# Tap blocks of a convolution built on ScalarE instead of streamed, earlier weight loads and four store buffers, in a Mamba-style layer on 8 cores

### What does this kernel compute?

```python
u = _rmsnorm(x, norm1_w)                       # x: layernormed input, [16, 2048, 1024]
uc = conv_general_dilated(u.T, dw_kernel, ...) # depthwise, 4 taps per channel
uc = uc @ pw_w.T + pw_b
xp = einsum('blhd,kd->blhk', uc heads, x_proj_w)   # dt_x, B, C
dt = softplus(einsum('blhr,dr->blhd', dt_x, dt_proj_w) + dt_proj_b)
def step(h, inp):                              # over 2048 time steps, 16 heads x 64 x 48 states
    a_bar = exp(dt_t[..., None] * A)
    h = a_bar * h + (dt_t * u_t)[..., None] * b_t[:, :, None, :]
    y_t = einsum('bhds,bhs->bhd', h, c_t)
y = y @ out_proj_w.T + out_proj_b
x1 = residual + y
s = x1 + (silu(h2 @ gate_w.T) * (h2 @ up_w.T)) @ down_w.T     # h2 = rmsnorm(x1)
g = silu(int8-style quantized linear(x))
out = x_raw + s * g
```

### What does the change do?

The store and reload of the tap blocks is gone, with its SyncE and GpSimd parts. ScalarE writes each 128x128 block as a scaled copy of the identity, 32 activations for each front, into the same two block sets. Weight loads of F and O get due times two steps earlier, and the first four loads of an O phase are issued ahead of that phase's other waits. The dt and dt*u stores use four buffers instead of two.

```diff
     def q_front(q, u):
-        if u == 0:
-            q_taps(q)
-        for o in range(8):
-            yield 46 + o
-            ...
-            q.dma_start(out=sl(kdb, (o % 2) * 512, 512), in_=g_kd[o]
-                        ).then_inc(s["kd_ld%d" % (o % 2)], 16)
         if u == 0:
             q_expand(q)
         for o in range(8):
-            yield 58 + o
+            yield 56 + o
             q_load(q, w0 + o, g_pw[o], 0, 1024)
         for k in range(20):
-            yield 71 + k
+            yield 69 + k
     def q_dt_store(q, u, c, o0, j):
-                    in_=FA(DTS + (j % 2) * 512)
+                    in_=FA(DTS + (j % 4) * 512)
...
-                    in_=BA(DUS + (j % 2) * 512)
+                    in_=BA(DUS + (j % 4) * 512)
     def q_out(q, u):
+        yield -12
+        for o in range(4):
+            q_load(q, w0 + o, g_op[o], 0, 1024)
         yield -8
...
-            yield o - 2
-            q_load(q, w0 + o, g_op[o], 0, 1024)
+            yield o - 4
+            if o >= 4:
+                q_load(q, w0 + o, g_op[o], 0, 1024)
...
-            yield MD + 5 * o // 2 - 6
+            yield MD + 5 * o // 2 - 8
             q_load(q, w0 + 8 + o, g_gu[o], 0, 2048)
...
-            yield DN + 7 * o // 2 - 3
+            yield DN + 7 * o // 2 - 5
             q_load(q, w0 + 24 + 2 * o, g_dn[o], 0, 2048)
             q_load(q, w0 + 25 + 2 * o, g_fq[o], 0, 1024)
-            if o >= 5:
-                q_out_store(q, u, b, t0, o - 5)
+            if o >= 6:
+                q_out_store(q, u, b, t0, o - 6)
     def t_front(t, u):
-            t.wait_ge(s["kd_ld%d" % (o % 2)], 16 * (4 * u + o // 2 + 1))
+            t.wait_ge(s["kd"], 4 * (8 * u + o + 1))
     def a_front(a, u):
+        def taps(o):
+            if o >= 2:
+                a.wait_ge(s["mm"], q0 + 24 + o - 1)
+            for k in range(4):
+                a.activation(out=sl(kdb, (o % 2) * 512 + k * 128, 128),
+                             in_=idf.ap(), func=AF.Copy,
+                             scale=sl(kcol, 4 * o + k, 1)
+                             ).then_inc(s["kd"], 1)
+        for o in range(2):
+            yield 47 + o
+            taps(o)
         yield from xq_evac(3)
         for o in range(8):
             q = q0 + 24 + o
             yield 51 + o
+            if 0 < o < 7:
+                taps(o + 1)
             a.wait_ge(s["mm"], q + 1)
     def v_front(v, u):
-            if j >= 2:
-                v.wait_ge(s["dt_st%d" % (j % 2)], 16 * (n // 2))
-                v.wait_ge(s["du_st%d" % (j % 2)], 16 * (n // 2))
+            if j >= 4:
+                v.wait_ge(s["dt_st%d" % (j % 4)], 16 * (n // 4))
+                v.wait_ge(s["du_st%d" % (j % 4)], 16 * (n // 4))
     def g_expand(g):
-        for o in range(8):
-            if o >= 2:
-                g.wait_ge(s["kd_st%d" % (o % 2)], 16 * (o // 2))
-            g.tensor_tensor(
-                out=sl(kdb, (o % 2) * 512, 512) ...,
-                in0=AP(idf, ...), in1=AP(kcol, 4 * o, ...),
-                op=ALU.mult).then_inc(s["kd"], 1)
         for k in range(8):
             g.wait_ge(s["r_ev"], k + 1)
```

More of the change, by code:

```diff
@@ L75, in build @@
     g_bcw = dint("g_bcw", [12, 128, 1024], BF16)
-    g_kd = dint("g_kd", [8, 128, 512], F32)
     g_dt = dint("g_dt", [NC, DH, H, TN], F32)
@@ L206, in dt_stored @@
     def dt_stored(e, n):
-        for i in range(2):
-            e.wait_ge(s["dt_st%d" % i], 64 * n)
-            e.wait_ge(s["du_st%d" % i], 64 * n)
+        for i in range(4):
+            e.wait_ge(s["dt_st%d" % i], 32 * n)
+            e.wait_ge(s["du_st%d" % i], 32 * n)
     def q_load(q, k, src, c0, n):
@@ L226, in q_setup @@
                     ).then_inc(s["xp_ld"], 16)
-    def q_taps(q):
-        for o in range(8):
-            q.wait_ge(s["kd"], o + 1)
-            q.dma_start(out=g_kd[o], in_=sl(kdb, (o % 2) * 512, 512)
-                        ).then_inc(s["kd_st%d" % (o % 2)], 16)
     def q_expand(q):
@@ L266, in q_front @@
         ph = ("F", u)
+        w0 = W0[ph]
         c, o0 = u // 2, (u % 2) * TS
@@ L311, in q_front @@
         if u == 0:
-            q_taps(q)
+            q_expand(q)
         for o in range(8):
-            yield 46 + o
-            if o >= 2:
[L316 to L319, removed]
-            q.dma_start(out=sl(kdb, (o % 2) * 512, 512), in_=g_kd[o]
-                        ).then_inc(s["kd_ld%d" % (o % 2)], 16)
-        if u == 0:
-            q_expand(q)
-        w0 = W0[ph]
-        for o in range(8):
-            yield 58 + o
+            yield 56 + o
             if u == 0 and o == 0:
@@ L346, in q_dt_store @@
                            [[TN, 128], [1, TS]]),
-                    in_=FA(DTS + (j % 2) * 512)
-                    ).then_inc(s["dt_st%d" % (j % 2)], 16)
+                    in_=FA(DTS + (j % 4) * 512)
+                    ).then_inc(s["dt_st%d" % (j % 4)], 16)
         q.wait_ge(s["du"], n + 1)
@@ L351, in q_dt_store @@
                            [[TN, 128], [1, TS]]),
-                    in_=BA(DUS + (j % 2) * 512)
-                    ).then_inc(s["du_st%d" % (j % 2)], 16)
+                    in_=BA(DUS + (j % 4) * 512)
+                    ).then_inc(s["du_st%d" % (j % 4)], 16)
     def q_out(q, u):
@@ L359, in q_out @@
         w0 = W0[ph]
+        yield -12
+        if u == 0:
+            q.wait_ge(s["op_cast"], 16 * 8)
+        for o in range(4):
+            q_load(q, w0 + o, g_op[o], 0, 1024)
         yield -8
@@ L373, in q_out @@
         else:
-            q.wait_ge(s["op_cast"], 16 * 8)
             q.wait_ge(s["gu_cast"], 16 * 16)
@@ L405, in q_out @@
         for o in range(8):
-            yield DN + 7 * o // 2 - 3
+            yield DN + 7 * o // 2 - 5
             q_load(q, w0 + 24 + 2 * o, g_dn[o], 0, 2048)
             q_load(q, w0 + 25 + 2 * o, g_fq[o], 0, 1024)
-            if o >= 5:
-                q_out_store(q, u, b, t0, o - 5)
-        for o in range(3, 8):
+            if o >= 6:
+                q_out_store(q, u, b, t0, o - 6)
+        for o in range(2, 8):
             yield DN + 7 * o // 2 + 13
@@ L1058, in v_front @@
             v.wait_ge(s["sp"], 3 * n + 3)
-            if j >= 2:
-                v.wait_ge(s["dt_st%d" % (j % 2)], 16 * (n // 2))
-                v.wait_ge(s["du_st%d" % (j % 2)], 16 * (n // 2))
-            v.tensor_tensor(out=FA(DTS + (j % 2) * 512),
+            if j >= 4:
+                v.wait_ge(s["dt_st%d" % (j % 4)], 16 * (n // 4))
+                v.wait_ge(s["du_st%d" % (j % 4)], 16 * (n // 4))
+            v.tensor_tensor(out=FA(DTS + (j % 4) * 512),
                             in0=FA(SA + (j % 2) * 512),
@@ L1066, in v_front @@
             v.wait_ge(s["dt"], n + 1)
-            v.tensor_tensor(out=BA(DUS + (j % 2) * 512),
-                            in0=FA(DTS + (j % 2) * 512), in1=FA(XH + j * 512),
+            v.tensor_tensor(out=BA(DUS + (j % 4) * 512),
+                            in0=FA(DTS + (j % 4) * 512), in1=FA(XH + j * 512),
                             op=ALU.mult).then_inc(s["du"], 1)
```

### Where does the old version spend its time?

How to read it: one execution, slowest core, us unless ns; L and a number is a source line. 1 busy time by engine, 2 the same in 40 slices (tenths; PEclk the granted TensorE clock), 3 DMA queues, 4 the chain that set the end, 5 groups by cost and what they waited for, 6 DMA issues and landing times.

```text
span 5751.7 us, 52036 instructions; the slowest of 8 cores (5716.9 to 5751.7 us)
## 1 busy us (share of the span) xinstructions
PE 3242.1 (56%) x10704; PEld 1194.3 (21%) x10704; DVE 4831.8 (84%) x2906; ACT 2822.9 (49%) x4137; POOL 3329.2 (58%) x1604
## 2 busy tenths in 40 slices
PE   2563465553455565656646556565665655733488
PEld 1220121210121221212212122221221221200133
DVE  0119979889989899999998988999999999999633
ACT  3544656554655554444465665444444344444322
POOL 2106756667766666666676666666666666677500
PEclk9775576675576688877857667887877877855699
DMA  5653656641344454444434444444444444422244
GB/s 83 144 114 99 86 114 116 110 118 48 73 93 105 82 128 101 106 109 109 113 79 95 102 89 126 104 114 108 101 110 109 100 126 99 114 61 51 73 148 153
DMA packets 310388, 590.94 MB, mean 103 GB/s; under 512 B 60672, under 2 KB 118144, under 8 KB 309440
## 3 DMA queue, kind: packets, MB, share of 16 engines
q1 hardware_dynamic: 308800, 570.83, 41.2%
q0 software_dynamic: 1280, 16.78, 2.7%
HBM read 519.35 MB, written 101.73 MB: 108 GB/s over the span
## 4 chain that ended last, share of the span: by engine, by line
DVE 40%; issue 19%; PE 15%; DMA 12%; ACT 10%; SPq 2%; POOL 1%; DVEq 1%; ACTq 0%; POOLq 0%
DVE hb L1168 31%; DVE wb L1150 6%; ACT pa L951 5%; PE pg L571 3%; PE pg L644 3%; DMA kdb<-g_kd 2%; PE pg L597 2%; DMA wst<-g_op 2%; DMA g_du<-ba 2%; PE pg L614 1%; DMA wst<-g_bcw 1%; PE pg L657 1%; DMA wst<-g_dn 1%; ACT cy L956 1%; PE pg L584 1%
## 5 line engine op out<-in xcount | busy, mean ns | idle before, releaser
L1260 POOL TENSOR_TENSOR mb<-hb,bcl 128x1024 bf16<-128x1024 f32 x1536 | 3264.1, 2126 | 1976.2 <-DVE wb L1150 1573.1
L951 ACT ACTIVATE pa<-dtr,cols 128x1024 f32<-128x1024 f32 x1536 | 1713.2, 1116 | 1957.6 <-DVE hb L1168 1947.5
L680 PE MATMUL py<-mb,sel 128*128 128x512 bf16 x3072 | 1190.9, 496 | 1427.1 <-POOL mb L1260 1341.3
L1168 DVE TENSOR_TENSOR_SCAN hb<-pa,wb 128x1024 f32<-128x1024 f32 x768 | 1710.9, 2269 | 147.7 <-ACT cy L956 145.8
L1168 DVE TENSOR_TENSOR_SCAN hb<-pa,cy,wb 128x1024 f32<-128x1024 f32 x768 | 1760.6, 2330 | 59.4 <-ACT pa L951 57.6
L1150 DVE TENSOR_TENSOR wb<-dur,bcl 128x3072 bf16<-128x3072 bf16 x512 | 937.2, 1831 | 13.0 <-DMA dur<-g_du 13.0
L680 PEld LDWEIGHTS py<-mb,sel 128*128 128x128 bf16 x3072 | 272.3, 105 | 2273.0 <-issue 2151.2
L644 PE MATMUL pg<-ba,wst 128*128 128x512 bf16 x2048 | 564.8, 432 | 265.6 <-DVE fa L1089 178.4
L597 PE MATMUL pg<-ba,wst 128*128 128x512 bf16 x1280 | 345.7, 422 | 161.9 <-DMA wst<-g_bcw 79.2
L644 PEld LDWEIGHTS pg<-ba,wst 128*128 128x128 bf16 x2048 | 209.9, 107 | 613.2 <-issue 457.2
L571 PE MATMUL pg<-fa,kdb 128*128 128x512 f32 x512 | 253.2, 645 | 147.2 <-DMA kdb<-g_kd 147.2
(11 more groups left out here) (101 smaller groups left out, 2419.3 us busy)
## 6 DMA issues: line engine op xcount, KB each, us to landing
dtr<-g_dt SPq DMA_DIRECT2D x256, 512.0 KB
dur<-g_du SPq DMA_DIRECT2D x256, 256.0 KB
wst<-g_gu SPq DMA_DIRECT2D x128, 512.0 KB, 7.7
wst<-g_dn SPq DMA_DIRECT2D x64, 512.0 KB, 9.6
wst<-g_bcw SPq DMA_DIRECT2D x96, 256.0 KB, 6.7
fa<-x SPq DMA_DIRECT2D x32, 512.0 KB, 9.2
g_xn<-fa SPq DMA_DIRECT2D x32, 512.0 KB, 16.1
kdb<-g_kd SPq DMA_DIRECT2D x64, 256.0 KB, 3.0
```

What stands on the lines that cost most here:

```text
L680: i = t.matmul(out=sl(py, hf * 512, 512), lhsT=sl(sel, d8 * 128, 128), rhs=sl(mb, (J % 4) * TN + hf * 512, 512), start=first, stop=last, s ...
L951: a.activation(out=sl(pa, (J % 2) * TN, TN), in_=sl(dtr, (dd % 3) * TN, TN), func=AF.Exp, scale=col(C_A + ti)).then_inc(s["exp"], 1)
L1168: v.tensor_tensor_scan(out=sl(hb, (J % 3) * TN, TN), data0=sl(pa, (J % 2) * TN, TN), data1=sl(wb, (g % 2) * 3072 + (j % 3) * TN, TN), init ...
L1260: g.tensor_tensor(out=sl(mb, (J % 4) * TN, TN), in0=sl(hb, (J % 3) * TN, TN), in1=sl(bcl, ((c % 2) * 12 + 6 + ti) * TN, TN), op=ALU.mult). ...
```

### How long did it take before?

| what | before |
|---|---|
| time, median of 3 | 5728.29 us |
| the profiled execution: time, span of its slowest core | 5753.35 us, 5751.7 us |
| VectorE busy | 4831.8 us (84%) |
| TensorE / ScalarE / GpSimd busy | 3242.1 / 2822.9 / 3329.2 us |
| chain that ended last, by engine | DVE 40%, issue 19%, PE 15%, DMA 12%, ACT 10% |
| of it, transfers by tile | `kdb<-g_kd` 2%, `wst<-g_op` 2%, `g_du<-ba` 2%, `wst<-g_bcw` 1%, `wst<-g_dn` 1% |
| one scan (L1168), one `wb` product for three scans (L1150) | 2269 to 2330 ns, 1831 ns |
| ScalarE, one activation of 128x1 (L956), of 128x512 from SBUF (L892) | 188 ns, 630 ns |
| first and second pass through the convolution start | 131 us, 323 us |
| VectorE in windows 5100 to 5400 us | 100% busy |

### What happened to the run time?

The kernel now needs 3.4% less time.

The kernel takes 5550.44 us, the median of 4 runs (5513.42 to 5591.94), against 5728.69 us before; the ratio is 0.9656 with a 95% interval of 0.9595 to 0.9717. The times of one kernel spread with the granted clock of its cores, so beside the medians the text compares, on one chip, the fastest runs and the "undisturbed dies" (halves of a chip, four cores each, with a mean granted clock of 0.735 or more in a run; the figure is the median over such dies of the middle of their core times).

A forecast was written before the change was run, and what follows sets the result against it. VectorE was taken to set the pace in the threaded phases, and the front itself to be the path ahead of the scan. Gains of 58 + 70 + 50 + 50 + 8 - 15, about 221 us, gave 5507 us, between 5435 and 5600.

The forecast's parts named there:

- Ahead of the scan: First two fronts: without tap stores, the GpSimd work held by them and the second front's tap load, about 58 us gained.
- Within the scan: Threaded phases: of VectorE's 205 us of scan waits, 70 us were put on the taps, nearly all gained.
- The earlier loads: Scan waits: half of the remaining 135 us was put on the earlier weight loads, of which 50 us come back.
- The four buffers: Stores of dt and dt*u: four buffers remove most of VectorE's 63.5 us of store waits, 50 us gained.
- The end: Last two O phases: they find their first weights loaded, 8 us gained.
- ScalarE's taps: Every front: 32 activations of 0.3 us, mostly within ScalarE's wait for the convolution, 15 us lost in all.

### Why was the prediction right, and where a term was off?

The kernel became faster by 178 us between the medians (5728.69 to 5550.44 us) and by 240 us between the profiled spans (5751.7 to 5511.9 us); 221 us had been forecast. The execution profiled before was 25 us slower than the median of its kernel, so the gain lies between the two figures; fastest run against fastest run on one chip it is 218 us (5731.4 to 5513.1 us). **The main cause is the tap blocks**: with ScalarE making them and nothing else changed, the kernel took 125 us less than the kernel before (fastest runs on one chip, 5582.7 against 5707.4 us), more than half of the whole gain. The earlier weight loads alone gave 67 us, the four buffers alone 11 us by the same measure.

- *Ahead of the scan, 58 us were expected* from the first front's tap stores, the GpSimd work behind them and the second front's tap load. It is 68 us (419.7 to 351.3 us), and the tap part alone is enough for it: with it this stretch is 351.0 us, on a chip where it is 404.5 us with the earlier loads alone and 407.1 us with the buffers alone. The first pointwise product starts at 134 us, as forecast (132 us), instead of 176 us.
- *Within the scan, 70 us were put on the taps.* The mechanism held: TensorE waited for a tap load, ScalarE sat in program order behind that convolution, and the scan starved, once for 19 us. With the tap part alone the scan's waits fell by 87 us (205.1 to 118.5 us); of the time that this kernel gained on its chip, 63 to 75 us fall within the scan, the cost of making the taps taken off. That the load came late, and not that it was large, is shown by a kernel that still streams the taps but issues the first two loads of a front ahead of the last tile of its norm part: 63 us of the scan's waits went (to 142.3 us).
- *The earlier loads were put at 50 us within the scan.* Alone, they took 42 us off the scan's waits (205.1 to 162.8 us), close to the forecast, and the whole kernel gained 67 us. The term left out that the same loop issues the stores of dt and dt*u: with the loads alone and two buffers, VectorE's 45 us of waits for those stores within the scan were gone too.
- *The four buffers were put at 50 us, and this step failed.* The reasoning took VectorE's 63.5 us of waits for stores from 300 us on, of which 18 us lay outside the scan, as time that would come back. Alone, the buffers removed every such wait, but the median stayed (5731.67 us against 5731.93 us), and compared at an equal granted clock the gain is some 10 to 20 us. Part of the waits came back as the next ones: TensorE's wait for the next weights within the scan rose from 79.2 to 92.2 us, and ahead of the scan some 31 us of waits for the stores gave way to 24.5 us more of waits for ScalarE at the same instruction; where the rest went is open. In the full change most of the store waits within the scan would have gone without the buffers, since the earlier loads already end them; the full change without the buffers was not run.
- *The end was put at 8 us gained, and it lost 9 us* (335.2 to 344.4 us). The weights of the last phases do come earlier, but TensorE waits just as long for the transfer of `g_y` (the scan's result, which that phase multiplies with the weights), which is issued right behind them. The two rows are TensorE's waits behind the scan, before and after:

```profile
PE pg L614 <- DMA wst<-g_op: 27.4, 3, 17.1
```

```profile
PE pg L601 <- DMA ba<-g_y: 30.6, 2, 19.3
```

With the loads alone the stretch behind the scan is 345.8 us, with the taps alone 335.2 us, so the loss belongs to the loads part. Whether its later output stores make it, as VectorE's longer waits for `fa<-xT` (4.7 to 20.3 us) suggest, was not tried.
- *ScalarE's taps were put at 15 us.* One takes 390 ns, not the 0.3 us estimated between 188 ns and 630 ns. Writing each twice added 100 us of work and 25 us of time, so the taps cost some 25 us of the gain (an estimate at that rate). The Trainium skill, "ScalarE: Activation LUTs", section "What ACT_TABLE_LOAD costs", gives 186 ns plus 0.833 ns for each element, and about 93 ns for each operand that is a pointer to a column. An estimate from these figures, for 128 elements and a scale from a column, is 386 ns, and the trace agrees (389 ns median).

That the sum came out nearer than its parts is in part luck: too much for the buffers, the wrong sign at the end and too little for making the taps were made up by the stretch ahead of the scan and by the earlier loads, which also ended the store waits that the buffers were meant to end.

### What carries over to other kernels?

When phases share one program order on each engine, a small transfer that is issued late can stop the bottleneck for much longer than it moves bytes: first look at what the issuing queue had to do ahead of it, then move it up, or make the data on an engine that has idle time near the use. Waits that stand in a row within the same steps need not each pay back when removed: a later one can take over a part, as the wait for the next weights did here when the store waits went. Before adding buffers, see whether an earlier issue of the same transfers already ends the wait.

### What did the runs show of the hardware?

- A ScalarE copy of 128x128 f32 within SBUF, with a per-partition scale from a column, takes 390 ns, where an activation of 128x1 took 188 ns.
- Loads of one size, issued by one engine, landed after very different times: of the 64 tap loads of 256 KB in the kernel before, the median landed after 3.0 us, and the first one of a threaded front, issued behind other transfers, after 8.7 to 19.0 us.
- Behind the scan the granted clock differed between cores of one die: in the run with the tap part alone two cores had 0.77 and took 383 and 387 us, while the other two of that die had 0.92 and took 335 and 334 us for the same work. In the profiled execution of the full change two had 0.84 and took 364 to 366 us, and the other six had 0.90 to 0.92 and took 341 to 347 us. A gain at the end of this kernel below some 50 us is therefore to be read from cores at the same clock.
